# Attention scores as fp32r head and rest on four row tiles, masks from a table, and one plan that runs the first half of the experts amid the attention

### What is the reference?

```python
# x: (4, 1024, 128); 16 heads of 8 columns; 8 experts of 256, top 2
def mixer(x):                       # on layernorm(x), without scale
    q, k = feature(x @ Wq + bq), feature(x @ Wk + bk)      # exp(-x^2/2)
    coeff = jnp.sum(q * k, axis=-1, keepdims=True)         # per head
    return (coeff * (x @ Wv + bv)) @ Wo + bo
def attention(x):                   # causal
    scores = jnp.einsum('bqhd,bkhd->bhqk', q, k)
    scores = jnp.where(mask, -jnp.inf, scores)
    attn = jax.nn.softmax(scores / np.sqrt(HEAD_DIM), axis=-1)
    return jnp.einsum('bhqk,bkhd->bqhd', attn, v).reshape(b, t, EMB) @ wo + bo
def moe_ff(x):
    weight = ...                    # softmax of the two largest of x @ gate_w
    h = silu(einsum('td,edh->eth', x, w1)) * einsum('td,edh->eth', x, w2)
    return einsum('etd,te->td', einsum('eth,ehd->etd', h, w3), weight)
x = x + mixer(layernorm(x))
n = layernorm(x)
y = n + attention(layernorm(n) * scale + shift)
x = x + y + moe_ff(layernorm(y) * scale + shift)
```

### What was edited?

Nearly every line of the program is rewritten; the arithmetic of the front, of the gating and of the products with the values and the experts stays.

- Scores: a query and a key are split into two fp32r parts, and three products of 8 rows and one row more (the maximum, in two parts, against -1) make 32 rows for one head. The four heads of a group lie on the four 32-row tiles of TensorE. Per chunk, six transfers with a stride of four rows place the operands, in place of 24 transfers by half. There are no mask rows; ScalarE no longer clears the key operand.
- Masks: the table for the maxima comes from memory. The exponentials of causal blocks get the triangle and then a minimum with a column of 0 or 3e38, both on GpSimd.
- Maxima go group by group in both halves, and can start when the first chunk is placed; the exponentials take two key tiles of one head at a time, in two banks.
- Experts: the first half of the queries passes the experts amid the attention of the second. It takes one bank, and silu as tanh: tanh and a copy on ScalarE, a sum and product on VectorE, a product on GpSimd. The second half passes them as before, with Silu, in banks that the maxima leave.
- The parameters come in two transfers, issued by ScalarE; one list made at build time orders all engines.

```diff
-PRODUCTS = ((0, 0), (0, 1), (0, 2), (1, 0), (1, 1), (2, 0))
-MASK_ROW = len(PRODUCTS) * HD
-MAX_ROW = 96
-ROWS = MAX_ROW + 2
+QUERY_PARTS, KEY_PARTS = (0, 1, 0), (0, 0, 1)
+ROWS = 4 * HD
+MAX_ROW, MAX_STEP = 3, 16
...
-CONTEXTS = [(g, h * HALF, (h + 1) * HALF) for g, h in
-            ((0, 0), (1, 0), (2, 0), (0, 1), (1, 1), (3, 0), (2, 1), (3, 1))]
-MAX_UNITS = [("max", g, t, i, at) for g, lo, hi in CONTEXTS for t in range(lo // P, hi // P)
-             for i in range(HG) for at in range(0, W * (t + 1), BANK)]
+CONTEXTS = [(g, h) for h in range(2) for g in range(NG)]
+MAXIMA = [(c, t, i, 0) for c in range(NG) for t in range(TH) for i in range(HG)] + \
+    [(c, t, i, at) for c in range(NG, NCTX) for t in range(TH, TQ) for at in (0, BANK) for i in range(HG)]
+PAIRS = [(c, j) for c, (_, h) in enumerate(CONTEXTS) for j in range(0, (h + 1) * HALF // BLOCK, 2)]
...
-EXP_RING = 3
-UP_RING = 3
+NB = 3
+EXP_BANKS = 2
+UPS = 2 * EXPERTS * KH
+EARLY_UPS = EXPERTS * KH
+LATE_UP_BANKS = (7, 0, 1)
+MAX_BANK, EXP_BANK, MISC_BANK, PV_BANK, EARLY_UP_BANK, LATE_DOWN_BANK = 0, 3, 5, 6, 7, 2
...
-                def load(op, parts, side, part, columns, loaded):
-                    for row, product in enumerate(PRODUCTS):
-                        if product[side] == part:
-                            sp.dma_start(op[row * HD:(row + 1) * HD], parts[:, part, columns]).then_inc(loaded, 16)
-                sp.wait_ge(sem("hidden_rows_cast"), 1)
-                for op, row, first, n, at, width in (
-                        (kop, MASK_ROW, 0, NT, 0, SEQ), (qop[0], MASK_ROW, NT, NT, 0, HALF),
-                        (qop[1], MASK_ROW, NT, NT, HALF, HALF), (kop, MAX_ROW, 2 * NT, 2, 0, SEQ)):
-                    sp.dma_start(op[row:row + n, :, :], hidden_bf[first:first + n, at:at + width].unsqueeze(1)
-                                 .to_broadcast([n, HEADS, width])).then_inc(sem("hidden_placed"), 16)
-                def rows_of_half(half, part):
-                    sp.wait_ge(sem(f"part{part + 1}_done"), 2 * NC // 2 * (half + 1))
-                    own, keys = (slice(half * n // 2, (half + 1) * n // 2) for n in (OWN, SEQ))
-                    load(qop[half][:, :, :], qp, 0, part, own, heads_in[half])
-                    load(kop[:, :, keys], kp, 1, part, keys, heads_in[half])
+                def rows(c):
+                    keys, queries = slice(c * W, (c + 1) * W), slice(c * WQ, (c + 1) * WQ)
+                    if c == 0:
+                        sp.wait_ge(sem("qop_cleared"), 1)
+                        sp.wait_ge(sem("clears"), NG)
+                    sp.wait_ge(sem("heads"), c + 1)
+                    for r, part in enumerate(QUERY_PARTS):
+                        if part == 0:
+                            sp.dma_start(qop[r::4, :, queries], qparts[:, part, queries]).then_inc(rows_in[c], 16)
+                    for r, part in enumerate(KEY_PARTS):
+                        if part == 0:
+                            sp.dma_start(kop[r::4, :, keys], kparts[:, part, keys]).then_inc(rows_in[c], 16)
+                    sp.wait_ge(sem("rests"), c + 1)
+                    for r, part in enumerate(QUERY_PARTS):
+                        if part:
+                            sp.dma_start(qop[r::4, :, queries], qparts[:, part, queries]).then_inc(rows_in[c], 16)
+                    for r, part in enumerate(KEY_PARTS):
+                        if part:
+                            sp.dma_start(kop[r::4, :, keys], kparts[:, part, keys]).then_inc(rows_in[c], 16)
...
-                def part3(c):
-                    for n, (parts, rest_, w) in enumerate(((kp, kr, W), (qp, qr, WQ))):
-                        at = slice(c * w, (c + 1) * w)
-                        pool.wait_ge(sem("part2_done"), 2 * c + n + 1)
-                        g_.tensor_tensor(parts[:, 2, at], rest_[:, at], parts[:, 1, at], ALU.subtract)\
-                            .then_inc(sem("part3_done"), 1)
-                def cast_hidden(c):
-                    if c == 2:
-                        dve.wait_ge(sem("hidden_rows_loaded"), 16)
-                        v.tensor_copy(hidden_bf[:, :], hidden_in[:, :]).then_inc(sem("hidden_rows_cast"), 1)
-                def part2(c):
-                    for n, (parts, rest_, w) in enumerate(((kp, kr, W), (qp, qr, WQ))):
-                        to = slice(c * w, (c + 1) * w)
-                        act.wait_ge(sem("rest_done"), 2 * c + n + 1)
-                        a.copy(parts[:, 1, to], rest_[:, to]).then_inc(sem("part2_done"), 1)
...
-                def select(n):
-                    pool.wait_ge(sem("exp_done"), EXPS_UNTIL[n])
-                    d = probs[n % NB][0:BLOCK, :, 0:BLOCK]
-                    g_.affine_select(out=d, in_=d, compare_op=ALU.is_ge, fill=0.0, base=0,
-                                     pattern=[[0, HG], [1, BLOCK]], channel_multiplier=-1).then_inc(sem("select_done"), 1)
+                def select(s):
+                    m, i = SELECTS[s]
+                    c, j = PAIRS[m]
+                    first = tile_of(c, j)[1]
+                    pool.wait_ge(sem("exponential"), m * HG + i + SELECT_HEADS)
+                    d = probs_of(m)[:, i:i + SELECT_HEADS, :].rearrange("p h (s q) -> p (h s) q", q=first)[:, :, 0:BLOCK]
+                    own_keys = d[0:BLOCK]
+                    g_.affine_select(out=own_keys, in_=own_keys, compare_op=ALU.is_ge, fill=0.0, base=0,
+                                     pattern=[[0, 2 * SELECT_HEADS], [1, BLOCK]], channel_multiplier=-1)\
+                        .then_inc(sem("triangle"), 1)
+                    pool.wait_ge(sem("triangle"), s + 1)
+                    g_.tensor_scalar(d, d, seen, None, ALU.min).then_inc(sem("select"), 1)
...
+                def hidden_early(u):
+                    m, k = divmod(u, KH)
+                    pool.wait_ge(sem("gated"), u + 1)
+                    if m >= 2:
+                        pool.wait_ge(sem("down"), m - 1)
+                    g_.tensor_tensor(hid_early[m % 2][:, k, :], gated[u % 2], up_copy[u % 2], ALU.mult)\
+                        .then_inc(sem("hidden"), 1)
...
-                def clear_keys(n):
-                    half = HG // 2
-                    view = kop[0:MAX_ROW, n * half:(n + 1) * half, :].rearrange("p h k -> p (h k)").bitcast(F32)
-                    a.mul(view, power[0:MAX_ROW, 0:1].to_broadcast([MAX_ROW, half * SEQ // 2]), 0.0)\
-                        .then_inc(sem("kop_cleared"), 1)
...
-                    t_.matmul(ring_buf[n][:, 0:end - at], qop[t // TH][0:MAX_ROW, h, t % TH * P:(t % TH + 1) * P],
-                              kop[0:MAX_ROW, h, at:end], start=True, stop=True).then_inc(sem("ring_ready"), 1)
+                def head_rows(op, g, i, columns):
+                    return op[ROWS * i:ROWS * (i + 1), g, columns].bitcast(F32R)
+                    t_.matmul(max_b[n % MAX_BANKS][:, 0:end - at], head_rows(qop, g, i, slice(t * P, (t + 1) * P)),
+                              head_rows(kop, g, i, slice(at, end)), start=True, stop=True).then_inc(sem("scores"), 1)
...
-                    for k in range(heads_):
-                        h = g * HG + i + k
-                        last = t_.matmul(exp_buf[u % EXP_RING][:, k * w:(k + 1) * w],
-                                         kop[0:ROWS, h, j * P:(j + 1) * P],
-                                         qop[HALF_OF[c]][0:ROWS, h, lo % HALF:lo % HALF + w],
-                                         start=True, stop=True)
-                    last.then_inc(sem("st_done"), 1)
+                    at = 0
+                    for jj in (j, j + 1):
+                        first, w = tile_of(c, jj)
+                        last = t_.matmul(exp_b[e % EXP_BANKS][:, at:at + w], head_rows(kop, g, i, slice(jj * P, (jj + 1) * P)),
+                                         head_rows(qop, g, i, slice(h * HALF + first, (h + 1) * HALF)),
+                                         start=True, stop=True)
+                        at += w
+                    last.then_inc(sem("exponents"), 1)
...
-                        pe.wait_ge(sem("exp_done"), len(EXPS))
+                    if u <= EARLY_UPS:
+                        if u:
+                            pe.wait_ge(sem("gated"), u)
+                        else:
+                            pe.wait_ge(sem("v_out"), NC)
+                    elif u <= EARLY_UPS + 2:
+                        pe.wait_ge(sem("maximum"), len(MAXIMA))
+                    else:
+                        pe.wait_ge(sem("hidden_late"), u - EARLY_UPS - 2)
...
+                def gated_unit(u):
+                    dve.wait_ge(sem("up_copy"), u + 1)
+                    if u >= 2:
+                        dve.wait_ge(sem("hidden"), u - 1)
+                    v.scalar_tensor_tensor(gated[u % 2], tanh[u % 2], 1.0, up_bank(u, 0), ALU.add, ALU.mult)\
+                        .then_inc(sem("gated"), 1)
+                def tanh_unit(u):
+                    act.wait_ge(sem("up"), u + 1)
```

(272 more changed lines are left out.)

1260 lines of the change are left out of this document (502 added, 758 removed).

### Where does the old version spend its time?

The page is one execution under the profiler, slowest core; times in us unless marked ns, Lnnn a source line. Parts: engine busy times, 40 slices in busy tenths (PEclk is TensorE's granted clock), DMA queues, the critical chain, the costliest instruction groups (busy, mean ns, idle before and its releaser), DMA issues.

```text
span 179.4 us, 3505 instructions; the slowest of 8 cores (173.8 to 179.4 us)
## 1 busy us (share of the span) xinstructions
PE 144.8 (81%) x1152; PEld 93.2 (52%) x1152; DVE 121.7 (68%) x444; ACT 85.4 (48%) x180; POOL 58.9 (33%) x106
## 2 busy tenths in 40 slices
PE   6633968645007869997999899999999999999993
PEld 2223846424002224443444444445446999999992
DVE  6937478761007977899788999970537687778663
ACT  8443667446500014554186376669787423333330
POOL 4663055579990007478004402210404010010000
PEclk9997599995555555798589999999999999999999
DMA  5489400434555510000500000000000000010001
GB/s 96 91 272 348 176 2 0 47 58 91 105 101 106 103 25 3 1 4 0 108 13 2 1 5 0 1 5 1 5 0 0 4 0 4 0 29 5 0 0 29
DMA packets 7430, 8.26 MB, mean 46 GB/s; under 512 B 963, under 2 KB 6595, under 8 KB 7029
## 3 DMA queue, kind: packets, MB, share of 16 engines
q1 hardware_dynamic: 7413, 8.05, 19.4%
HBM read 4.41 MB, written 0.26 MB: 26 GB/s over the span
## 4 chain that ended last, share of the span: by engine, by line
PE 60%; DMA 11%; issue 10%; DVE 9%; SPq 3%; ACT 3%; POOL 2%; DVEq 0%; ACTq 0%
PE ps L1201 13%; PE ps L1143 10%; PE ps L1095 10%; PE ps L1128 9%; PE ps L1216 8%; DMA kop<-kp 4%; DMA hidden_in<-hidden_rows 4%; DVE probs L695 2%; DMA qop<-maxrows 2%; POOL rr L507 2%; PE ps L1112 2%; SPq L443 1%; DVE unread L723 1%; PE ps L1053 1%; ACT probs L981 1%
## 5 line engine op out<-in xcount | busy, mean ns | idle before, releaser
L723 DVE CUSTOM_DVE_ANT_0 unread<-ps,hidden 128x512 bf16<-128x512 f32 (+1 forms) x96 | 52.9, 592 | 16.6 <-PE ps L1095 16.5
L981 ACT ACTIVATE probs<-ps 128x512 f32<-128x512 f32 (+1 forms) x80 | 40.7, 558 | 41.8 <-PE ps L1128 41.2
L1095 PE MATMUL ps<-kop,qop 96*128 96x512 bf16 (+1 forms) x96 | 34.3, 422 | 12.9 <-DMA kop<-kp 11.6
L591 POOL TENSOR_SCALAR_AFFINE_SELECT probs<-probs 64x256 f32<-64x256 f32 x32 | 13.1, 409 | 58.4 <-ACT probs L981 58.4
L1128 PE MATMUL ps<-qop,kop 98*128 98x256 bf16 (+3 forms) x192 | 27.4, 260 | 1.2 <-DMA qop<-maxrows 1.2
L1143 PE MATMUL ps<-probs,vop 128*32 128x256 f32 (+3 forms) x384 | 27.0, 355 | 0.4 <-ACT ctxT L990 0.4
L1095 PEld LDWEIGHTS ps<-kop,qop 96*128 96x128 bf16 x96 | 9.0, 105 | 28.8 <-issue 13.8
L1005 ACT ACTIVATE kp<-ps 128x256 f32<-128x256 f32 x32 | 12.3, 384 | 23.8 <-PE ps L1201 23.7
L1128 PEld LDWEIGHTS ps<-qop,kop 98*128 98x128 bf16 x192 | 16.3, 104 | 12.9 <-issue 5.7
L1201 PE MATMUL ps<-h_head,w_head 128*128 128x256 f32 x64 | 19.5, 304 | 0.0
L878 DVE TENSOR_TENSOR kr<-ps,kp 128x256 f32<-128x256 f32 x32 | 13.4, 423 | 8.4 <-ACT kp L1005 8.0
(11 more groups left out here) (127 smaller groups left out, 199.7 us busy)
## 6 DMA issues: line engine op xcount, KB each, us to landing
w_s<-w SPq DMA_DIRECT2D x3, 1024.0 KB, 13.0
kop<-kp SPq DMA_DIRECT2D x12, 128.0 KB
qop<-qp SPq DMA_DIRECT2D x12, 64.0 KB
xs<-x SPq DMA_DIRECT2D x4, 128.0 KB, 3.6
mats_s<-mats SPq DMA_DIRECT2D x2, 256.0 KB, 6.4
kop<-hidden_bf SPq DMA_DIRECT2D x1, 256.0 KB
yo<-y SPq DMA_DIRECT2D x2, 128.0 KB, 2.5
xo<-xy SPq DMA_DIRECT2D x2, 128.0 KB, 3.4
```

Of the source, the lines that this page charges most:

```text
L591: g_.affine_select(out=d, in_=d, compare_op=ALU.is_ge, fill=0.0, base=0, pattern=[[0, HG], [1, BLOCK]], channel_multiplier=-1).then_inc(se ...
L723: v.tensor_tensor_reduce(out=unread[n % 2][:, 0:end - at], in0=ring_buf[ring_at[MAX_UNITS[n]]][:, 0:end - at], in1=hidden[:, SEQ - W * (t ...
L981: a.activation(probs[n % NB][:, i:i + heads, 0:w], exp_buf[u % EXP_RING][:, 0:heads * w].rearrange("p (i q) -> p i q", i=heads), ACT.Exp, ...
L1095: t_.matmul(ring_buf[n][:, 0:end - at], qop[t // TH][0:MAX_ROW, h, t % TH * P:(t % TH + 1) * P], kop[0:MAX_ROW, h, at:end], start=True, st ...
```

### What were the times without the change?

| | before |
|---|---|
| time, median of 3 runs (lowest to highest) | 179.79 us (178.98 to 185.07) |
| span of the profiled execution, slowest core | 179.4 us (8 cores: 173.8 to 179.4) |
| PE busy | 144.8 us (81%) |
| PEld busy | 93.2 us (52%) |
| DVE busy | 121.7 us (68%) |
| ACT busy | 85.4 us (48%) |
| POOL busy | 58.9 us (33%) |
| mean granted TensorE clock, median of a die | 0.884 and 0.893 |

### Did it help?

The kernel now needs 12.9% more time.

The changed kernel takes 203.67 us (median of 5 runs, 201.70 to 204.02), the kernel before 180.0 us: 1.129 times as long, 95% interval 1.121 to 1.138. The forecast was 149 us. Medians are of all executions; ratios and their intervals compare the quicker ones alone, since in some executions the cores of one die run a few per cent longer at a lower granted clock.

The account below looks back on a forecast made before the run. Before the change, front latency, then VectorE in the maxima, then TensorE in the experts were taken as limits. Gains of 12 us by the last maximum and 18 after gave 179.8 - 12 - 18 = 150; predicted 149 us, 136 to 162.

Parts of the forecast that it names:

- pricing of TensorE in the attention: Attention: TensorE has little room, 11.63 of 12 us busy between 118 and 130 us, but 32-row score matmuls may overlap.
- a rival at 185 us: Attention: one-bank expert round trips, doubled GpSimd masking and TensorE at half clock make overlapped work serial; slower 0.03.
- the second step that failed: After the last maximum: eight experts moved ahead, less the second half's chain and GpSimd's second pass, net gain about 18 us.
- First maximum: Front: operands placed chunk by chunk, so the first maximum comes near 30 us instead of 55.
- Last maximum: End of the maxima: estimated at 106 us, a gain of about 12, with the 96 maxima unchanged.
- GpSimd's second pass: Causal blocks in the attention: a second pass over every block, named as standing against the gain, without its own size.
- After the last maximum: Tail of exponentials, second-half latency and 16 experts: about 61 us in the old kernel, net gain about 18.
- moved 18.5 us of experts ahead into the attention: Experts: eight of 16 move ahead into the attention, worth 18.5 us of TensorE time if it finds room.
- Last experts: End of the kernel: experts at 1.42 + 0.89 = 2.3 us each.
- Chain of the second half: From last context to first expert: some 9 us, now less well covered, counted against the gain.

### Why was the prediction wrong?

The changed kernel took 203.67 us against 180.0, 13% longer, where 149 us had been forecast.

**The main cause is TensorE's clock.** The change lets each score and exponent matmul contract 32 rows (one head on one row tile) in place of 96 or 98. With that the granted clock stayed at 0.50 (1.2 GHz) from 40 to 118 us while TensorE was busy 74.82 of 78 us; in the kernel before it was at 1.00 (2.4 GHz) from 95 to 118 us with 22.21 of 23 busy. Two runs show it from both sides. The kernel before with 32 rows and nothing else changed took 221.3 us in place of 180.6, at clock 0.50 through 65 us in which TensorE was busy throughout. The changed kernel with all 128 rows, and the exponential's scale fitted to that, took 184.3 in place of 203.7, at clock 1.00 from 60 to 118 us. So the rows account for 19.4 of the 23.7 us by which the changed kernel is slower. The Trainium skill (TensorE: Matmul & The Clock Gate, What's actually happening) says that the gate follows how busy the engine has been recently. By busy time alone the 65 us of the kernel with 32 rows should have lifted it; the measurement decides, and here rows in use counted, not only time in use.

The step of the forecast that failed is its pricing of TensorE in the attention. It took TensorE's time from the kernel before, at the clock which that kernel ran at, and hoped that score matmuls of 32 rows on four row tiles would overlap and so make room for the experts. A half clock through the attention it named only as one part of a rival at 185 us, with a chance of 3% for slower. The overlap came in part: four matmuls of 256 columns on different tiles took 0.59 us together, where four on one tile (bf16) took 1.06 at the same clock. But only 86 of 288 started within 0.02 us of the one before, and the half clock took more than this gave: with all rows, thus with no overlap at all, the kernel was 19.4 us faster. The room did not come either, and the second step that failed hangs on it: behind the last maximum 18 us less than before had been forecast, and it was 10.1 us more (see below).

**First maximum: forecast 30 us, measured 40.0.** Chunk by chunk placement works; each transfer of keys lands in 2.1 us (median), where the chain of before sat 7.99 us in one. But VectorE's last normalization took 6.85 us (30.8 to 37.7 us) where the other seven took 0.33 to 1.11, beside GpSimd's run of nine subtractions on SBUF (32.1 to 38.3 us, 0.72 us each) and the residual step ahead of it. Holding GpSimd back until it was done brought it to 1.41 us, the first maximum to 34.2 and the time to 197.8. The Trainium skill (SBUF — State Buffer, SBUF: two separate sides) has VectorE and GpSimd share one port pair that one of them holds exclusively. The trace agrees in kind; the 6.85 us are more than any one GpSimd instruction there, 1.25 us at most, so VectorE waited through a run of them.

**Last maximum: forecast 106 us, measured 129.4 at its end.** With all 128 rows it ended at 115.4, with GpSimd's second masking pass out as well at 110.7, and with GpSimd also held back at the last normalization at 105.1; in time these steps gave 19.4, 7.2 and 5.2 us. That 105.1 lies so near 106 is in part luck: the maxima began at 34.6 and not at 30, in a kernel that leaves the second pass out.

**GpSimd's second pass: named, not priced.** A minimum over 128x256 took 0.92 us where the triangle took 0.41, so 32 of them add 29.4 us. At the half clock it hid behind TensorE: leaving it out gave 2.4 us by the medians, 3.9 by the lowest. At the full clock it gave 7.2.

**After the last maximum: forecast 43 us, measured 70.6** (200.0 - 129.4), against 60.5 before (179.4 - 118.9). This miss, 27.6 us, is larger than the 23.4 us before the last maximum, and most of it stays with all 128 rows, the second pass out and GpSimd held: 64.6 us (169.7 - 105.1). The forecast moved 18.5 us of experts ahead into the attention. In the changed kernel 24 of the first half's 96 up matmuls (4 of 16 steps of six) had run by 129 us, and no down matmul, the first of which came at 131.7; in the kernel with those three edits 26 had run by 105 us. The exponents were no further either: 60 of 192 still to do, 64 before. TensorE had little room before: it was busy 85.80 of 90 us up to the last maximum in the changed kernel, and 68.25 of 71 in the one with the three edits. So the experts fell into the tail they were to leave, where it was busy 25.90 of the first 27 us. Whether room or the order of the work held them back was not separated; no other order was tried.

**The other terms.** Last experts: 1.43 + 0.89 us each, unchanged, as forecast. Chain of the second half from its last value matmul (165.5 us) to its first up step (174.7): 9.2 us, some 9 forecast.

The lowest of the runs, 171.9 us, adds the scores of four heads and leaves the second mask out; it tells what the causes cost, not what this computation would take in full. Of the 23 us between it and the forecast 149, the tail accounts for 22 (64.6 against 43).

### What carries over to other kernels?

Before matmuls are cut to fewer rows, ask what holds the clock up: the 32-row form lets neighbours on different row tiles overlap, but it cost a factor of two in clock while the attention lasted, and on balance 19.4 us. Row tiles help only matmuls of different tiles that stand ready side by side, here 86 of 288. If each head needs only 32 rows, a stationary operand with zeros in the other heads' rows gives the same sums with all 128 rows in the instruction; whether zeros lift the clock as data does was not measured here. Work moved "amid" another stage is a gain only if the bottleneck engine of that stage has room; count how many of its instructions have run when that stage ends.

### What did the runs show of the hardware?

- A TensorE busy for 65.00 of 65 us with matmuls of 32 rows (bf16, 64 to 512 columns), the value matmuls of 128 rows among them, stayed at granted clock 0.50; the same instructions with 96 and 98 rows ran at 1.00 (22.21 of 23 us busy). In fp32r the same: 0.50 with 32 rows (74.82 of 78 us busy), 1.00 with 128 (51.96 of 58).
- At clock 0.50 four 32-row matmuls of 256 columns on different row tiles took 0.59 us together (fp32r), and four on one tile 1.06 us (bf16).
- A VectorE instruction of 128x128 f32, SBUF to SBUF, took 6.85 us (median of such instructions 0.37) beside a gapless run of GpSimd instructions of 0.72 us each; with the run held back it took 1.41.
- GpSimd's minimum with a column, 128x256 f32, took 0.92 us.
